# Response products two groups later, results over x2, and the scaling of x2 on VectorE

## The chip, the cores and the metric

One core of a Trainium2 chip runs the whole program. Its engines are TensorE (PE in the rows, its weight loads PEld), VectorE (DVE), ScalarE (ACT), GpSimd (POOL) and SyncE (SP). The metric is device microseconds of one launch. Before the change the median of three runs is 171.51 us (171.27 to 171.95).

## The reference

The input x has 128 sequences of 32 tokens and 128 features, f32. Four stages follow one another.

```
x  = rotate pairs of features by theta[b], phi[b]
x1 = LN(gelu(x Wi[e1] + bi[e1]) Wo[e1] + bo[e1] + x) * g[e1] + be[e1]     # 8 experts, hidden 512
x2 = LN(up(expert_e2(gelu(down x1)) + emb[e2]) + x1) * gamma + beta        # 16 domains, adapter of 32
strength[b] = sigmoid(relu(mean_s(x2[b]) w1' + b1) w2' + b2) * sigmoid(safety[b])
out = x2 + strength[b] * ((x2 basis) basis'[:, :32] resp_w' + resp_b + safety_bias)
```

`basis` comes from a Gram-Schmidt of U and V (32 columns each). The three products of the last line are folded into one 128x128 matrix M.

## The kernel before

The first stage, up to about 115 us, gathers the sequences by expert into 38 windows and runs the two large products of each; the Gram-Schmidt steps run beside it. The change does not touch it.

The second stage takes the 128 sequences in NQ = 8 groups of 16 sequences, so a group is 512 tokens, held as one tile of 128 partitions by 4 x 128 numbers. All five engines run programs of their own that are written out as loops over t, and each loop body calls one step for each of several groups. An engine works through its program in order; only semaphores tie the engines together. So the order of the calls in a loop body is the schedule. I call the work of one value of t a slot. In the kernel before, the steps of group k are:

- TensorE: `down(k)` in slot k-1, `expert(k)` and `up(k)` in slot k (`up` writes a PSUM bank UP[k%2], first four transposes of x1, then four products that need ScalarE's `eobd`), `back(k)` in slot k+2 (four transposes of y2 into bank 3), `gate(k)` in slot k+3 (the small product of the pooled sums), `response(k)` in slot k+3 right behind it (a bias product and four products with M, into bank 5 or 6), `strength(k)` in slot k+4.
- ScalarE: `hidden(k)` (a gelu), `spread(k)` (writes `eobd`) in slot k, `normalize(k)` (y2 from the PSUM bank) in slot k+1, `x2_T(k)` in slot k+2, `gate_h1(k)` in slot k+3, `gate_tanh(k)` in slot k+4.
- VectorE: `statistics(k)` and `variance(k)` in slot k, `pool_sum(k)` in slot k+3, `strengths(k)` and `finish(k)` in slot k+4. `finish` forms out = response * strength + x2.
- GpSimd: `rstd2(k)` in slot k (the power -0.5 at L318 and a product at L321), `scale_shift(k)` in slot k+1 (x2k = y2 * gamma at L329, + beta at L331), `store(k)` in slot k+4 (an indirect DMA that scatters the rows, L336).

Buffers close the loops: `up(i)` waits for `y2_done` of i-2, `response(i)` waits for `o_done` of i-2, `gate(i)` for the tanh of i-1, `normalize(k)` for the scaling and the transposes of k-2, `finish(k)` for the store of k-2 (oS has two buffers), `rstd2(i)` for the normalization of i-2 (ln2s has two).

Names in rows: `y` is y2 (or y1), `bank` a PSUM bank, `ln2s` the four rows of layer norm numbers of a group, `lnr` gamma and beta as rows, `stt_` the strengths, `stg` the tanh, `h` the hidden row of the gate, `rb` the bias row of the response.

## Time and profile before

| | |
|---|---|
| median of three runs | 171.51 us |
| the profiled execution | 170.61 us |
| its span in the trace | 168.6 us |
| PE busy | 148.9 us (88%) |
| DVE busy | 111.7 us (66%) |
| ACT busy | 108.6 us (64%) |
| POOL busy | 107.7 us (64%) |

The span is what the trace records between the first and the last instruction; 2.0 us of the profiled execution lie outside it. Shares are means over the whole span and mix the first stage with the second. For the second stage one reads stretches of it. PEclk is the granted TensorE clock as a share of 2.4 GHz: 1.00 is that level, 0.50 is 1.2 GHz.

### The profile page before, as it was taken

How to read it: one execution, taken by the hardware profiler on the slowest of the kernel's cores; microseconds unless marked ns; L12 is line 12 of the kernel's file. 1: busy time of each engine (PE TensorE's matmuls, PEld its weight loads, DVE VectorE, ACT ScalarE, POOL GpSimd, SP SyncE). 2: the span in 40 equal slices, each digit the busy share in tenths (PEclk: the TensorE clock that was granted, in tenths of full speed). 3: DMA queues.
4: the chain of work that ended last, by engine and by line, in shares of the span. 5: the costliest groups of instructions: out<-in, count | busy, mean ns of one | idle time of the engine just before them, and what ended most of it. 6: DMA issues, size and time to landing. Idle time of an engine off the chain costs nothing.

```text
span 168.6 us, 4339 instructions
## 1 busy us (share of the span) xinstructions
PE 148.9 (88%) x1217; PEld 138.3 (82%) x1217; DVE 111.7 (66%) x523; ACT 108.6 (64%) x333; POOL 107.7 (64%) x208
## 2 busy tenths in 40 slices
PE   6778799986999999999999999998999999962850
PEld 2467699976999999999999999986898999962850
DVE  0667757691788787878798887532348578693650
ACT  3045456852778888787888767655699889855310
POOL 5144127972677878797877772322259999999962
PEclk9999999997899999999999999999999999999555
DMA  4999236997383996454454443000000010111131
GB/s 101 380 378 377 95 107 196 307 298 288 88 291 124 226 203 193 130 147 136 116 166 128 124 123 77 6 0 4 0 0 4 2 63 28 41 62 62 62 120 67
DMA packets 14008, 22.43 MB, mean 133 GB/s; under 512 B 5865, under 2 KB 6306, under 8 KB 13858
## 3 DMA queue, kind: packets, MB, share of 16 engines
q1 hardware_dynamic: 11932, 16.39, 32.0%
q0 software_dynamic: 1584, 5.24, 9.1%
q10 hardware_dynamic: 470, 0.53, 1.1%
q8 instruction: 10, 0.16, 0.4%
q14 instruction: 12, 0.10, 0.2%
HBM read 17.16 MB, written 2.65 MB: 117 GB/s over the span
## 4 chain that ended last, share of the span: by engine, by line
PE 69%; DMA 10%; POOL 7%; DVE 5%; issue 3%; ACT 3%; POOLq 1%; ACTq 0%; SPq 0%
PE bank L841 20%; PE bank L859 20%; DMA wi<-in_l_w 7%; PE bank L987 4%; PE bank L973 4%; DMA xg<-in_x,gi 3%; PE bank L868 3%; PE bank L829 3%; POOL out L336 2%; PE bank L854 2%; POOL x2k L331 2%; PE bank L779 2%; PE bank L997 2%; PE bank L1021 2%; POOL x2k L329 1%
## 5 line engine op out<-in xcount | busy, mean ns | idle before, releaser
L434 ACT ACTIVATE hT<-bank,vecW 128x128 f32<-128x128 f32 x152 | 43.7, 371 | 5.4 <-PE bank L841 4.9
L841 PE MATMUL bank<-xT,wi 128*128 128x128 f32 x304 | 42.8, 286 | 2.9 <-DMA wi<-in_l_w 2.2
L859 PE MATMUL bank<-wo,hT 128*128 x304 | 43.1, 286 | 0.0
L841 PEld LDWEIGHTS bank<-xT,wi 128*128 128x128 f32 x304 | 39.3, 202 | 3.5 <-DMA wi<-in_l_w 2.3
L859 PEld LDWEIGHTS bank<-wo,hT 128*128 128x128 f32 x304 | 37.8, 195 | 0.5
L282 POOL TENSOR_TENSOR gsv<-Zp,phalf 64x1 f32<-64x1 f32 x32 | 22.9, 715 | 23.4 <-DVE Zp L649 23.2
L417 ACT ACTIVATE x1T<-bank,vecW 128x128 f32 x38 | 17.5, 460 | 14.9 <-PE bank L868 14.8
L294 POOL TENSOR_TENSOR rstd<-ve,mhalf 128x1 f32<-128x1 f32 x38 | 21.0, 553 | 3.2
L645 DVE BATCH_NORM_STATS2 bst<-bank 128x6 f32<-128x128 f32 x38 | 10.9, 288 | 11.4 <-PE bank L859 11.3
L614 DVE SCALAR_TENSOR_TENSOR xr<-xg,tr,xr 128x128 f32<-128x128 f32 x40 | 16.4, 422 | 0.6 <-ACT xr L377 0.6
L661 DVE TENSOR_SCALAR y<-bank,mv,rstd 128x128 f32<-128x128 f32 x38 | 15.1, 397 | 0.6 <-POOL rstd L294 0.6
L478 ACT ACTIVATE y<-bank,ln2s 128x128 f32<-128x128 f32 x32 | 12.0, 460 | 3.1 <-POOL ln2s L321 3.1
L291 POOL TENSOR_SCALAR ve<-mv 128x1 f32<-128x1 f32 x38 | 7.3, 193 | 10.4 <-DVE mv L652 10.4
L269 POOL DMA_INDIRECT xg<-in_x,gi x10 | 10.1, 1014 | 4.3 <-issue 1.6
L318 POOL TENSOR_TENSOR ln2s<-ln2s,mhalf 128x4 f32<-128x4 f32 x8 | 8.2, 1028 | 7.2 <-DVE ln2s L756 7.1
L744 DVE BATCH_NORM_STATS2 bst<-bank 128x6 f32<-128x128 f32 x32 | 7.1, 286 | 7.9 <-PE bank L987 7.5
L383 ACT ACTIVATE xT<-bank 128x512 f32<-128x512 f32 x10 | 6.0, 597 | 8.8 <-PE bank L829 8.8
L868 PE MATMUL bank<-cst,y 128*128 128x128 f32 x38 | 11.4, 300 | 0.1
L665 DVE TENSOR_SCALAR gsv<-gsv 64x1 f32<-64x1 f32 x32 | 4.7, 146 | 9.1 <-POOL gsv L282 6.2
L854 PE MATMUL bank<-cst,xT 128*128 128x128 f32 x38 | 10.6, 278 | 0.1
L331 POOL TENSOR_TENSOR x2k<-x2k,lnr 128x512 f32<-128x512 f32 x8 | 10.1, 1269 | 0.6
L1021 PEld LDWEIGHTS bank<-M,x2T 128*128 128x128 f32 x64 | 10.1, 225 | 0.3
(209 smaller groups left out, 296.8 us busy)
## 6 DMA issues: line engine op xcount, KB each, us to landing
wi<-in_l_w SPq DMA_DIRECT2D x38, 256.0 KB, 3.0
wo<-in_l_w SPq DMA_DIRECT2D x1, 2048.0 KB, 10.2
dW<-zeros SPq DMA_DIRECT2D x1, 2048.0 KB, 10.4
prm<-in_params SPq DMA_DIRECT2D x1, 852.5 KB, 5.7
dw_by_batch<-dG SPq DMA_DIRECT2D x1, 512.0 KB, 3.9
dW<-dw_by_batch SPq DMA_DIRECT2D x4, 128.0 KB
eobd<-zeros SPq DMA_DIRECT2D x1, 256.0 KB, 3.0
cst<-in_const_f ACTq DMA_DIRECT2D x1, 193.5 KB, 5.8
```

The lines of the kernel that those rows point to most:

```text
L282: pool.tensor_tensor(gsv[:, 0:1], Zp[:, w:w + 1], phalf[0:2 * A, :], ALU.pow)\
L294: pool.tensor_tensor(rstd[:, p:p + 1], ve[:, p:p + 1], mhalf[:, 0:1], ALU.pow)\
L331: pool.tensor_tensor(v, v, b2, ALU.add).then_inc(s["x2k_done"], 1)
L417: act.activation(x1T[:, :, bass.ds(at_w, Q * SO)], T1[:, 0:NP].rearrange("p (g k) -> p g k", g=G), ACT.Identity, scale=vecW[:, IC, w:w + 1 ...
L434: act.activation(hT[:, w % 2, c * NP:(c + 1) * NP], half(w, c), ACT.Gelu, bias=vecW[:, c, w:w + 1]).then_inc(s["gelu_done"], 1)
L614: dve.scalar_tensor_tensor(parts4(xr, k % 2)[:, :, o], parts4(xg, k)[:, :, i_], tr[:, k, c:c + 1], parts4(xr, k % 2)[:, :, o], ALU.mult, A ...
L661: dve.tensor_scalar(y1[:, u % NY, :], OT[u % 3][:, 0:NP], mv[:, u % 2, 0:1], rstd[:, u % 2:u % 2 + 1], ALU.subtract, ALU.mult).then_inc(s[ ...
L841: last = mm(half(w, c), wi[:, w % NWI, c * D:(c + 1) * D], xT[:, w, :], start=True, stop=True)
L854: mm(OT[w % 3][:, 0:NP], xT[:, w, :], ident, is_transpose=True, start=True, stop=False)
L859: last = mm(OT[w % 3][:, 0:NP], hT[:, w % 2, c * NP:(c + 1) * NP], wo[:, bass.ds(e, 1), c * D:(c + 1) * D].rearrange("p o d -> p (o d)"), ...
L868: pe.transpose(T1[:, 0:NP], y1[:, w % NY, :], ident).then_inc(s["y1T_done"], 1)
L1021: last = mm(z[:, g * D:(g + 1) * D], x2T[:, i % 2, g * D:(g + 1) * D], M[:, :], start=False, stop=(g == G - 1))
```

## The change

- `response(k)` runs on TensorE in slot k+5 (LAG = 5) and not in slot k+3, still behind `gate(k+2)`. The loop ends with slot 7, and what is left is written out by hand: the responses of groups 3 to 7 stand there.
- x2T and x2k have a buffer for each of the 8 groups, ln2s has 4. `x2_T` and GpSimd drop their waits for a free buffer.
- `finish(k)` writes its result over x2k of the group, so oS is gone, and with it the wait for the store of k-2. It runs in slot k+5, between `strengths` and `statistics`.
- The product with gamma (`scale(k)`) moves from GpSimd to VectorE, in slot k+1 behind `variance(k+1)`. GpSimd keeps `shift(k)`, the addition of beta; that of the last group is on VectorE too.
- GpSimd's stores stand in slot k+5, ahead of `rstd2`; those of groups 3 to 7 come behind all of its other work.

VectorE, the whole slot 6 in the kernel before. The rows begin with `pool_sum(3)`, and the response whose bank `finish(2)` reads was issued one slot earlier.

```order
L719 TENSOR_REDUCE pooled<-x2T 128x16 [waits h1_mm,x2T_done]
L726 SCALAR_TENSOR_TENSOR stt_<-stg,saf 128x1 [waits tanh_done]
L737 SCALAR_TENSOR_TENSOR oS<-bank5,stt_,x2k 128x512 [waits x2k_done,out_done0,z_done3,st_done]
L744 BN_STATS bst2<-bank2 128x6 [waits up_done]
L744 BN_STATS bst2<-bank2 128x6 x3
L748 BN_AGGR mv2<-bst2 128x2 [waits bst2_done,nmean2_done]
L748 BN_AGGR mv2<-bst2 128x2 [waits bst2_done] x3
L756 TENSOR_SCALAR ln2s<-mv2 128x4 [waits y2_done,mv2_done]
L757 TENSOR_SCALAR ln2s<-mv2 128x4
```

VectorE, the same slot in the changed kernel. L710 is `pool_sum`, L716 `strengths`, L726 `finish(1)`, L733 and L737 `statistics(6)`, L745 and L746 `variance(6)`, L755 `scale(5)`.

```order
L710 TENSOR_REDUCE pooled<-x2T 128x16 [waits h1_mm,x2T_done]
L716 SCALAR_TENSOR_TENSOR stt_<-stg,saf 128x1 [waits tanh_done]
L726 SCALAR_TENSOR_TENSOR x2k<-bank6,stt_,x2k 128x512 [waits x2k_done,z_done3,st_done]
L733 BN_STATS bst2<-bank2 128x6 [waits up_done]
L733 BN_STATS bst2<-bank2 128x6 x3
L737 BN_AGGR mv2<-bst2 128x2 [waits bst2_done,nmean2_done]
L737 BN_AGGR mv2<-bst2 128x2 [waits bst2_done] x3
L745 TENSOR_SCALAR ln2s<-mv2 128x4 [waits y2_done,mv2_done]
L746 TENSOR_SCALAR ln2s<-mv2 128x4
L755 TENSOR_TENSOR x2k<-y2,lnr 128x512 [waits y2_done]
```

The slot gained a product of 128x512, and its `finish` reads a response which TensorE issues in this slot, behind its `up` and `gate`.

TensorE, the last rows before, from `strength(5)` on. L1007 is `gate`, L1018 and L1021 `response`, L1027 `strength`, L997 `back`.

```order
L1027 MATMUL bank7<-prm,h1 128x1 [waits h1_done]
L997 MATMUL bank3<-cst,y2 128x128 [waits x2T_done,y2_done]
L997 MATMUL bank3<-cst,y2 128x128 x3
L1007 MATMUL bank7<-pooled,prm 128x16 [waits tanh_done,pool_done]
L1018 MATMUL bank5<-rb3,ones3 128x512 [waits o_done,x2T_done]
L1021 MATMUL bank5<-M,x2T 128x128 x4
L1027 MATMUL bank7<-prm,h1 128x1 [waits h1_done]
L1007 MATMUL bank7<-pooled,prm 128x16 [waits tanh_done,pool_done]
L1018 MATMUL bank6<-rb3,ones3 128x512 [waits o_done,x2T_done]
L1021 MATMUL bank6<-M,x2T 128x128 x4
L1027 MATMUL bank7<-prm,h1 128x1 [waits h1_done]
```

TensorE, the last rows of the changed kernel. L1017 is `back`, L1027 `gate`, L1038 and L1041 `response`, L1047 `strength`.

```order
L1017 MATMUL bank3<-cst,y2 128x128 [waits x2T_done,y2_done]
L1017 MATMUL bank3<-cst,y2 128x128 x3
L1027 MATMUL bank7<-pooled,prm 128x16 [waits tanh_done,pool_done]
L1038 MATMUL bank6<-rb3,ones3 128x512 [waits o_done,x2T_done]
L1041 MATMUL bank6<-M,x2T 128x128 x4
L1047 MATMUL bank7<-prm,h1 128x1 [waits h1_done]
L1038 MATMUL bank5<-rb3,ones3 128x512 [waits o_done,x2T_done]
L1041 MATMUL bank5<-M,x2T 128x128 x4
L1027 MATMUL bank7<-pooled,prm 128x16 [waits tanh_done,pool_done]
L1038 MATMUL bank6<-rb3,ones3 128x512 [waits o_done,x2T_done]
L1041 MATMUL bank6<-M,x2T 128x128 x4
L1047 MATMUL bank7<-prm,h1 128x1 [waits h1_done]
```

Before, two gates, two responses and two strengths stood behind the last `back`; now two gates, three responses and two strengths, with `response(6)` ahead of `gate(7)`.

GpSimd, the last rows before. L318 and L321 are `rstd2(7)`, L329 and L331 `scale_shift`, L336 a store.

```order
L336 DMA out_0<-oS,row_i 1024x512 [waits o_done]
L318 TENSOR_TENSOR ln2s<-ln2s,mhalf 128x4 [waits ve2_done,y2_done]
L321 TENSOR_TENSOR ln2s<-ln2s 128x4 [waits rstd2_done,nmean2_done]
L329 TENSOR_TENSOR x2k<-y2,lnr 128x512 [waits o_done,y2_done]
L331 TENSOR_TENSOR x2k<-x2k,lnr 128x512 [waits x2k_a]
L336 DMA out_0<-oS,row_i 1024x512 [waits o_done]
L329 TENSOR_TENSOR x2k<-y2,lnr 128x512 [waits o_done,y2_done]
L331 TENSOR_TENSOR x2k<-x2k,lnr 128x512 [waits x2k_a]
L336 DMA out_0<-oS,row_i 1024x512 [waits o_done] x3
```

GpSimd, the last rows of the changed kernel. L317 and L320 are `rstd2`, L325 is `shift`, L330 a store.

```order
L330 DMA out_0<-x2k,row_i 1024x512 [waits o_done]
L317 TENSOR_TENSOR ln2s<-ln2s,mhalf 128x4 [waits ve2_done,y2_done]
L320 TENSOR_TENSOR ln2s<-ln2s 128x4 [waits rstd2_done,nmean2_done]
L325 TENSOR_TENSOR x2k<-x2k,lnr 128x512 [waits x2k_a]
L330 DMA out_0<-x2k,row_i 1024x512 [waits o_done] x5
```

Behind the last `rstd2`, two products, one addition and the store between them are gone (the additions and the product of group 7 are VectorE's now); five stores stand together at the end.

```diff
--- before.py
+++ after.py
@@ -20,7 +20,8 @@
     NSLOT = W * Q
     WP = -(-W // 4) * 4
     NP = 128
-    NK = 4
+    NL = 4
+    LAG = 5
     NY = 4
     NWI = 4
     G = 4
@@ -124,11 +125,11 @@
         hid = sb("hid", [NP, 2, H * S])
         eobd = sb("eobd", [NP, G, H, Q, SO])
         bst2, mv2 = sb("bst2", [NP, G, 6]), sb("mv2", [NP, 2, G, 2])
-        ln2s = sb("ln2s", [NP, 2, 4, G])
+        ln2s = sb("ln2s", [NP, NL, 4, G])
         y2 = sb("y2", [NP, 2, TQ])
         lnr = sb("lnr", [NP, 2, D])
-        x2T = sb("x2T", [D, 2, TQ])
-        x2k = sb("x2k", [NP, NK, TQ])
+        x2T = sb("x2T", [D, NQ, TQ])
+        x2k = sb("x2k", [NP, NQ, TQ])
 
         tt_s = sb("tt_s", [A, 2, A])
         uo_t, ur, vo = sb("uo_t", [A, D]), sb("ur", [A, A]), sb("vo", [D, A])
...
@@ -305,28 +305,22 @@
                     pool.wait_ge(s["diag_done"], 1)
                     pool.tensor_tensor(gsv[:, 6:7], gsv[:, 5:6], phalf[0:2 * A, :], ALU.pow).then_inc(s["dpow_done"], 1)
 
-            g2 = lnr[:, 0, :].rearrange("p (o d) -> p o d", o=1).broadcast_to([NP, G, D])
             b2 = lnr[:, 1, :].rearrange("p (o d) -> p o d", o=1).broadcast_to([NP, G, D])
             pool.wait_ge(s["ld_rows"], 16 * 2)
             pool.wait_ge(s["sorted_done"], 1)
 
             def rstd2(i):
 
-                p = i % 2
-                after(pool, "y2_done", i - 1)
+                p = i % NL
+                after(pool, "y2_done", i - NL + 1)
                 pool.wait_ge(s["ve2_done"], i + 1)
                 pool.tensor_tensor(ln2s[:, p, 1, :], ln2s[:, p, 0, :], mhalf[:, :], ALU.pow).then_inc(s["rstd2_done"], 1)
                 pool.wait_ge(s["nmean2_done"], i + 1)
                 pool.wait_ge(s["rstd2_done"], i + 1)
                 pool.tensor_tensor(ln2s[:, p, 3, :], ln2s[:, p, 2, :], ln2s[:, p, 1, :], ALU.mult).then_inc(s["nmr2_done"], 1)
 
-            def scale_shift(k):
-                p = k % 2
-
-                pool.wait_ge(s["y2_done"], k + 1)
-                after(pool, "o_done", k - NK + 1)
-                v = x2k[:, k % NK, :].rearrange("p (g d) -> p g d", g=G)
-                pool.tensor_tensor(v, y2[:, p, :].rearrange("p (g d) -> p g d", g=G), g2, ALU.mult).then_inc(s["x2k_a"], 1)
+            def shift(k):
+                v = x2k[:, k, :].rearrange("p (g d) -> p g d", g=G)
                 pool.wait_ge(s["x2k_a"], k + 1)
                 pool.tensor_tensor(v, v, b2, ALU.add).then_inc(s["x2k_done"], 1)
 
@@ -334,16 +328,16 @@
 
                 pool.wait_ge(s["o_done"], k + 1)
                 pool.indirect_dma_start(out_rows, bass.IndirectOffsetOnAxis(row_i[:, k:k + 1], 0),
-                                        oS[:, k % 2, :], None).then_inc(s[f"out_done{k % 2}"], 16)
-
-
-            for t in range(NQ + 4):
-                if 0 <= t - 4 < NQ:
-                    store(t - 4)
-                if 0 <= t < NQ:
-                    rstd2(t)
-                if 0 <= t - 1 < NQ:
-                    scale_shift(t - 1)
+                                        x2k[:, k, :], None).then_inc(s["out_done"], 16)
+
+            for t in range(NQ):
+                if t >= LAG:
+                    store(t - LAG)
+                rstd2(t)
+                if t >= 1:
+                    shift(t - 1)
+            for k in range(NQ - LAG, NQ):
+                store(k)
 
         def parts4(t, k):
 
@@ -470,22 +464,19 @@
 
             def normalize(k):
 
-                p = k % 2
+                p, r = k % 2, k % NL
                 act.wait_ge(s["nmr2_done"], k + 1)
                 after(act, "y2T_done", k - 1)
                 after(act, "x2k_a", k - 1)
                 for g in range(G):
                     last = act.activation(y2[:, p, g * D:(g + 1) * D], UP[p][:, g * D:(g + 1) * D], ACT.Identity,
-                                          scale=ln2s[:, p, 1, g:g + 1], bias=ln2s[:, p, 3, g:g + 1])
+                                          scale=ln2s[:, r, 1, g:g + 1], bias=ln2s[:, r, 3, g:g + 1])
                 last.then_inc(s["y2_done"], 1)
 
             def x2_T(k):
 
-                p = k % 2
                 act.wait_ge(s["y2T_done"], k + 1)
-                after(act, "z_done3", k - 1)
-                after(act, "pool_done", k - 1)
-                act.activation(x2T[:, p, :], bk[3][:, :], ACT.Identity, scale=lnc[:, 0:1], bias=lnc[:, 1:2])\
+                act.activation(x2T[:, k, :], bk[3][:, :], ACT.Identity, scale=lnc[:, 0:1], bias=lnc[:, 1:2])\
                    .then_inc(s["x2T_done"], 1)
 
 
@@ -716,14 +707,13 @@
                 p = k % 2
                 dve.wait_ge(s["x2T_done"], k + 1)
                 after(dve, "h1_mm", k - 1)
-                dve.reduce_sum(pooled[:, p, :], x2T[:, p, :].rearrange("p (g b o) -> p b g o", g=G, o=SO), axis=AX.XY)\
+                dve.reduce_sum(pooled[:, p, :], x2T[:, k, :].rearrange("p (g b o) -> p b g o", g=G, o=SO), axis=AX.XY)\
                    .then_inc(s["pool_done"], 1)
 
             def strengths(k):
-                p = k % 2
                 dve.wait_ge(s["tanh_done"], k + 1)
 
-                dve.scalar_tensor_tensor(stt_[:, p:p + 1], stg[:, :], 1.0, saf[:, 0, k:k + 1], ALU.add, ALU.mult)\
+                dve.scalar_tensor_tensor(stt_[:, k:k + 1], stg[:, :], 1.0, saf[:, 0, k:k + 1], ALU.add, ALU.mult)\
                    .then_inc(s["st_done"], 1)
 
             def finish(k):
@@ -731,10 +721,9 @@
                 p = k % 2
                 dve.wait_ge(s["st_done"], k + 1)
                 dve.wait_ge(s["z_done3"], k + 1)
-                dve.wait_ge(s["x2k_done"], k + 1)
-
-                after(dve, f"out_done{p}", 16 * (k // 2))
-                dve.scalar_tensor_tensor(oS[:, p, :], Z3[p][:, :], stt_[:, p:p + 1], x2k[:, k % NK, :], ALU.mult, ALU.add)\
+                dve.wait_ge(s["x2k_done"], min(k + 1, NQ - 1))
+
+                dve.scalar_tensor_tensor(x2k[:, k, :], Z3[p][:, :], stt_[:, k:k + 1], x2k[:, k, :], ALU.mult, ALU.add)\
                    .then_inc(s["o_done"], 1)
 
             def statistics(i):
@@ -750,24 +739,55 @@
 
             def variance(i):
 
-                p = i % 2
+                p, r = i % 2, i % NL
                 dve.wait_ge(s["mv2_done"], i + 1)
-                after(dve, "y2_done", i - 1)
-                dve.tensor_scalar(ln2s[:, p, 0, :], mv2[:, p, :, 1], EPS2, None, ALU.add).then_inc(s["ve2_done"], 1)
-                dve.tensor_scalar(ln2s[:, p, 2, :], mv2[:, p, :, 0], -1.0, None, ALU.mult).then_inc(s["nmean2_done"], 1)
-
-
-            for t in range(NQ + 4):
-                if 0 <= t - 3 < NQ:
+                after(dve, "y2_done", i - NL + 1)
+                dve.tensor_scalar(ln2s[:, r, 0, :], mv2[:, p, :, 1], EPS2, None, ALU.add).then_inc(s["ve2_done"], 1)
+                dve.tensor_scalar(ln2s[:, r, 2, :], mv2[:, p, :, 0], -1.0, None, ALU.mult).then_inc(s["nmean2_done"], 1)
+
+
+            g2 = lnr[:, 0, :].rearrange("p (o d) -> p o d", o=1).broadcast_to([NP, G, D])
+            dve.wait_ge(s["ld_rows"], 16 * 2)
+
+            def scale(k):
+
+                dve.wait_ge(s["y2_done"], k + 1)
+                dve.tensor_tensor(x2k[:, k, :].rearrange("p (g d) -> p g d", g=G),
+                                  y2[:, k % 2, :].rearrange("p (g d) -> p g d", g=G), g2, ALU.mult).then_inc(s["x2k_a"], 1)
+
+            def shift(k):
+                v = x2k[:, k, :].rearrange("p (g d) -> p g d", g=G)
+                dve.wait_ge(s["x2k_a"], k + 1)
+                dve.tensor_tensor(v, v, lnr[:, 1, :].rearrange("p (o d) -> p o d", o=1).broadcast_to([NP, G, D]), ALU.add)\
+                   .then_inc(s["shift_done"], 1)
+                dve.wait_ge(s["shift_done"], 1)
+
+            for t in range(NQ):
+                if t >= 3:
                     pool_sum(t - 3)
-                if 0 <= t - 4 < NQ:
+                if t >= 4:
                     strengths(t - 4)
-                if 0 <= t - 4 < NQ:
-                    finish(t - 4)
-                if 0 <= t < NQ:
-                    statistics(t)
-                if 0 <= t < NQ:
-                    variance(t)
+                if t >= LAG:
+                    finish(t - LAG)
+                statistics(t)
+                variance(t)
+                if t >= 1:
+                    scale(t - 1)
+            z = NQ - 1
+            pool_sum(z - 2)
+            strengths(z - 3)
+            finish(z - 4)
+            pool_sum(z - 1)
+            scale(z)
+            shift(z)
+            strengths(z - 2)
+            finish(z - 3)
+            pool_sum(z)
+            finish(z - 2)
+            strengths(z - 1)
+            finish(z - 1)
+            strengths(z)
+            finish(z)
 
         @block.tensor
         def _(pe):
...
@@ -1028,25 +1048,40 @@
                    start=True, stop=True).then_inc(s["st_mm"], 1)
 
 
-            for t in range(-1, NQ + 4):
+            for t in range(-1, NQ):
                 if t == 1:
                     turn(W - 1)
-                if 0 <= t < NQ:
+                if t >= 0:
                     expert(t)
-                if 0 <= t + 1 < NQ:
+                if t + 1 < NQ:
                     down(t + 1)
                 if t < 1:
                     turn(W - 2 + t)
-                if 0 <= t - 4 < NQ:
+                if t >= 4:
                     strength(t - 4)
-                if 0 <= t - 2 < NQ:
+                if t >= 2:
                     back(t - 2)
-                if 0 <= t < NQ:
+                if t >= 0:
                     up(t)
-                if 0 <= t - 3 < NQ:
+                if t >= 3:
                     gate(t - 3)
-                if 0 <= t - 3 < NQ:
-                    response(t - 3)
+                if t >= LAG:
+                    response(t - LAG)
+            z = NQ - 1
+            response(z - 4)
+            strength(z - 3)
+            back(z - 1)
+            gate(z - 2)
+            response(z - 3)
+            strength(z - 2)
+            back(z)
+            gate(z - 1)
+            response(z - 2)
+            strength(z - 1)
+            response(z - 1)
+            gate(z)
+            response(z)
+            strength(z)
 
 
 def kernel(**inputs):
```

## Rows read from the trace of the kernel before

**Rows 1.** Busy time by stretch: stretch, us, busy us and instructions per engine, PEclk, DMA.

```profile
148.00:156.00 8.00, 3.54 (x30) 3.24 (x29) 4.99 (x14) 4.72 (x13) 7.35 (x9) 1.00 0.17 66
156.00:163.00 7.00, 6.21 (x30) 5.88 (x30) 4.11 (x6) 1.93 (x5) 6.27 (x6) 0.52 0.18 69
```

**Rows 2.** Chain of waits from 150 us: start us, us, what.

```profile
151.83 1.05 POOL out L336
152.91 1.06 POOL ln2s L318
...
162.20 0.96 POOL out L336
```

**Rows 3.** Timeline of PE: start us, us, instructions, count, idle before.

```profile
129.23 0.29 PE L1007 MATMUL bank<-pooled,prm 128*128 128x16 f32 x2
129.37 0.38 PE L1018 MATMUL bank<-rb,ones 128*128 128x512 bf16 x1
...
130.48 0.22 PE L971 MATMUL bank<-in_group,brow 128*128 128x128 bf16 x1
...
135.14 0.22 PE L971 MATMUL bank<-in_group,brow 128*128 128x128 bf16 x1
...
148.10 1.05 PE L1021 MATMUL bank<-M,x2T 128*128 128x128 f32 x8
...
150.70 0.66 PE L997 MATMUL bank<-cst,y 128*128 128x128 f32 x4 [1.43 <-ACT y L478]
...
155.90 0.79 PE L997 MATMUL bank<-cst,y 128*128 128x128 f32 x4 [3.03 <-ACT y L478]
...
157.15 1.92 PE L1021 MATMUL bank<-M,x2T 128*128 128x128 f32 x8
```

**Rows 4.** Timeline of ACT.

```profile
127.09 1.09 ACT L463 ACTIVATE eobd<-bank 32x128 f32<-32x128 f32 x4
...
129.56 0.37 ACT L448 ACTIVATE h<-bank,prm 128x128 f32<-128x128 f32 x1 [0.32 <-PE bank L1007]
129.83 1.50 ACT L478 ACTIVATE y<-bank,ln2s 128x128 f32<-128x128 f32 x4
...
151.39 0.78 ACT L488 ACTIVATE x2T<-bank,prm 128x512 f32<-128x512 f32 x1 [0.59 <-PE bank L997]
```

**Rows 5.** Timeline of DVE, one slot.

```profile
137.69 0.16 DVE L726 SCALAR_TENSOR_TENSOR stt_<-stg,saf 128x1 f32<-128x1 f32 x1 [0.98 <-ACT stg L455]
137.88 0.75 DVE L737 SCALAR_TENSOR_TENSOR oS<-bank,stt_,x2k 128x512 f32<-128x512 f32 x1
138.75 0.89 DVE L744 BATCH_NORM_STATS2 bst<-bank 128x6 f32<-128x128 f32 x4
...
139.96 0.17 DVE L756 TENSOR_SCALAR ln2s<-mv 128x4 f32<-128x4 f32 x1
140.03 1.25 DVE L757 TENSOR_SCALAR ln2s<-mv 128x4 f32<-128x4 f32 x1
141.19 0.67 DVE L719 TENSOR_REDUCE pooled<-x2T 128x16 f32<-128x512 f32 x1
```

**Rows 6.** Timeline of POOL.

```profile
137.30 1.04 POOL L318 TENSOR_TENSOR ln2s<-ln2s,mhalf 128x4 f32<-128x4 f32 x1
...
139.98 1.27 POOL L331 TENSOR_TENSOR x2k<-x2k,lnr 128x512 f32<-128x512 f32 x1
...
164.79 0.95 POOL L336 DMA_INDIRECT out<-oS,row_i  x1 [1.63 <-DVE oS L737]
```

**Rows 7.** DVE groups by line and shape up to 120 us: busy us, mean ns.

```profile
L518 DVE TENSOR_TENSOR bo_rest<-prm,bo 24x128 f32<-24x128 f32 x1 | 0.3, 279 | 0.0
```

**Rows 8.** Line 282 on POOL, ns min/median/max; one instance, and DVE's line 614 beside it.

```profile
L282 POOL TENSOR_TENSOR gsv<-Zp,phalf x32: 576/758/772, 19.3 to 96.5; 64x1 f32<-64x1 f32 x32
...
89.98 0.76 POOL L282 TENSOR_TENSOR gsv<-Zp,phalf 64x1 f32<-64x1 f32 x1 [0.48 <-DVE Zp L649]
...
89.91 0.42 DVE L614 SCALAR_TENSOR_TENSOR xr<-xg,tr,xr 128x128 f32<-128x128 f32 x1
```

14 lines of the change are left out of this document (6 added, 8 removed).

## Prediction, made before the changed kernel ran

> **What bounds the kernel now.** I read the busy time by stretch first. From 148 to 156 us TensorE works 3.54 of 8.00 us while GpSimd works 7.35, and from 156 to 163 TensorE runs at a granted clock of 0.52 [rows 1]. The chain of waits names the same engine from about 150 us on: store, power, store, with GpSimd's work end to end, up to the store at 162.20 [rows 2]. Before that TensorE sets the pace: the slots of groups 4 and 5 begin at 130.48 and 135.14, 4.66 us apart, and no row between them shows idle time [rows 3]. So there are two regimes. Up to 148 us the slots are TensorE's, of which the response takes 1.11 us (129.37 to 130.48) [rows 3]; then GpSimd is late. Its power for group 7 could start at 150.4, when VectorE's variance of that group is written, but starts at 152.91, behind a store of 1.05 [rows 2]; `back(7)` therefore finds its input only at 155.90, after 3.03 us of idle TensorE [rows 3]. The last store starts at 164.79 [rows 6], 3.81 us ahead of the end of the span of 168.6.
>
> **The change, slots 0 to 4.** Nothing before 115 us moves. Slots 3 and 4 lose their response, 1.11 us each. What is late next is ScalarE. Its own round runs from `spread(3)` at 127.09 over TensorE's `up` and gate to the hidden row at 129.56 and to `normalize`, which starts at 129.83 and takes 1.50: 131.33 [rows 4], so 4.24 us, or 4.15 with the overlap of neighbours. So a slot without a response costs about 4.15 and not 4.66 - 1.11 = 3.55. `gate(0)` was at 129.23 [rows 3]; I take 129.3, because VectorE's new product may hold back the power of group 1 a little (below). Then `gate(1)` is at 133.45 and `gate(2)` at 137.6.
>
> **The new product on VectorE.** No row shows a VectorE product of 128x512 with both inputs in SBUF. From below, 128 numbers take 0.279 [rows 7]; from above, GpSimd takes 1.27 for the same size [rows 6]. Nearest are VectorE's two passes over 512 numbers, `finish` at 0.75 (one input in PSUM) and the sum at 0.67 [rows 5]. I take 0.68, 0.65 with the overlap of neighbours.
>
> **Slots 5 to 7: a new ring.** In these slots `finish(t-5)` stands ahead of `statistics(t)` and reads a response that TensorE issues in the same slot behind `gate(t-3)`, and the next gate needs a `pool_sum` that stands behind `scale`. So the round is gate 0.14 (129.23 to 129.37), response 1.11 [rows 3], `finish` to `statistics` 0.87 (137.88 to 138.75), `statistics` to the variance 1.21 (to 139.96), the two short instructions 0.15, `scale` 0.65, `pool_sum` 0.67 [rows 5], two handovers 0.05: 4.85 us. TensorE's own work is 4.66, so the ring is 0.2 longer. `gate(3)` comes at 137.6 + 4.85 = 142.45 and `gate(4)` at 147.3.
>
> **Contention of VectorE and GpSimd.** L757 began at 140.03 beside GpSimd's addition of 139.98 and took 1.25 us, to the addition's end [rows 5, 6]; elsewhere it takes 0.15. So a wide GpSimd operation holds such VectorE instructions to its end. In the new order GpSimd's addition starts when `scale` ends and lies beside `pool_sum`, which is not held (0.67, beginning inside the addition that ends at 141.25), and beside `strengths`, which may be held up to 1.1 us. But `finish` behind it waits for the response anyway, 1.25 us after the gate, so this costs nothing in the slots. The power is another matter. `strengths` at 137.69 took 0.16 while GpSimd's power ran from 137.30 for 1.04 [rows 5, 6]: it was not held. The other way round, the small power of L282 takes 0.576 at least and 0.758 in the middle, and the longer ones lie beside VectorE's L614 [rows 8]. So I take it that `scale` holds the power back until it has ended, which then ends 0.85 later. That is hidden: `normalize(t)` has to wait for the gate of the next slot anyway, and its numbers are there within 0.1 us of that.
>
> The Trainium skill, "SBUF — State Buffer", section "SBUF: two separate sides", says that the port pair shared by the two engines is an exclusive lock for a whole instruction, and that a VectorE instruction with two SBUF inputs contends only with a GpSimd operation that reads SBUF. The wide addition agrees with it (1.25 us); the power, which reads SBUF too, does not (0.16). By the rule `scale` would wait for a whole power wherever the power starts first, which is the third case below.
>
> **The drain, walked through.** Fast clock, from `gate(4)` at 147.3. TensorE: `response(2)` to 148.55, `response(3)` to 149.65, `strength(4)`, `back(6)` to 150.45. VectorE: `finish(2)` from 148.6, `statistics(7)` 149.47, variance 150.68, `scale(6)` to 151.5, `pool_sum(5)` to 152.15. GpSimd: the power of group 7 ends at 152.4 and the product at 152.6; before, 152.91 + 1.06 + 0.3 = 154.3. ScalarE: hidden row of group 5 at 152.5, `normalize(7)` 152.8 to 154.3, which was 154.34 to 155.85 before. TensorE: `back(7)` to 154.8, `x2_T(7)` to 155.6 (0.78 [rows 4]). VectorE from 154.35: `scale(7)`, `shift(7)`, `strengths(5)`, `finish(4)` (0.68 + 0.68 + 0.2 + 0.75, with handovers) to 156.75; `pool_sum(7)` to 157.35, `finish(5)` to 158.05. TensorE: `response(6)` needs the bank that `finish(4)` frees, so 156.8 to 157.9, `gate(7)` to 158.05, `response(7)`, which needs `finish(5)`, to 159.2, `strength(7)` to 159.5. Tanh to 159.8, `strengths(7)` to 160.0, `finish(7)` to 160.8, store at 161.05 (before, 0.28 passed from the end of the last `finish` to its store). GpSimd has issued the other stores by then: those of groups 3 to 6 need about 1.1 us each, and the last becomes free at about 160.4. With 3.81 us from the store to the end the span is 164.9, against 168.6: 3.7 us less. The gone wait for an output buffer (0.6 us before the last `finish`) is in that, since what is late there now is TensorE. With the 2.0 us outside the span the profiled time would be 166.9; the median stood 0.9 above the profiled time (171.51 against 170.61), so I say 167.8.
>
> **The rivals.**
> *The clock falls in the drain.* It fell at about 156 behind 3.03 us of idle TensorE; behind 1.43 us it did not [rows 3]. The new drain has one gap of 1.75 us (150.45 to 152.2), between the two, then 0.6 and 0.6. At 1.2 GHz the eight matmuls of a response take 1.92 instead of 1.05 [rows 3], with the bias product 1.1 more each. Two responses stand on the end's path, with a gate and a strength: 2.2 + 0.3 = 2.5. Time 170.3.
> *A ring dearer by a fraction.* GpSimd and VectorE meet in more places than I see, or `scale` takes over 1 us, or `normalize` becomes late: 1.1 us in each of the slots 5, 6 and 7 gives 167.8 + 3.3 = 171.1, with the clock kept. Nor is it excluded that ScalarE and not the response limits all slots from 3 on, which ends in the same place.
> *Slower: `scale` waits for the power.* If the power (1.04) holds the product as the wide addition holds L757, each of the slots 5, 6 and 7 grows by 1.1, since only `scale` stands between the variance and the next `pool_sum`. That alone eats 3.3 of the 3.7. It makes the ring 5.95 against 4.66 of TensorE's work, so TensorE gets gaps of 1.3 in each slot and a longer one in the drain, and the half clock adds 2.5: 173.6. It decides from some 1.2 us per slot on, or from 1.1 with the clock lost. For it speaks the 1.25 of L757, against it the 0.16 of `strengths` beside a power [rows 5, 6]. It also needs the power to start first, and the product is ready about 0.1 us earlier.
>
> **How the numbers follow.** The forecast 0.60; the clock 0.17; the dearer ring 0.12; slower 0.11. About 0.5% (0.9 us) is what a measurement of this kernel can tell from no change, so faster means under 170.65. Faster: 0.60 and most of the clock's case, 0.12, so 0.72. Within 0.5%: the rest of it and the dearer ring, 0.17. Slower 0.11. The forecast's own range is 166.4 to 169.3: `scale` between its bounds moves three slots and the drain by -0.4 to +0.6 each, the slot of ScalarE by 0.15. With the clock's case and most of the dearer ring it goes to 171.2.
>
> **What would show it.** PE in slots 3 and 4: gates 4.15 apart; from slot 5 on 4.85. DVE: the product at 0.68, right behind the variance, not at 1.0 or more. POOL: no store between the last power and `back(7)`; `normalize(7)` at about 152.8. PEclk 1.00 up to the last response, which ends at about 159.2. The last store at 161. I am wrong if the gates in slots 5 to 7 stand over 5.5 us apart, or if the clock row shows 0.5 before 157 us.

## The result, and the profile of the changed kernel

The changed kernel takes 166.45 us (median of 4 runs, 164.96 to 166.82) against 171.49 for the kernel before (4 runs, 171.27 to 171.95): a ratio of 0.973, 95% interval 0.966 to 0.979. Run again beside the experiments it gave 167.36, ratio 0.979 (0.973 to 0.985). Medians are over all runs of a kernel; the ratios leave out the runs in the slower of the two states that executions show, and compare with runs of the kernel before made on the same chip. Forecast were 167.8 and a range of 166.4 to 171.2, so the measured time lies 0.05 inside the lower end.

The profiled execution took 166.47 us with a span of 163.7, so 4.9 less than the 168.6 of before. Not all of that is the change. The first grouped product of group 0 (line 971 before, 991 after) ends the first stage, which the change doesn't touch. It starts at 115.80 before, at 114.43 in this profile, and at 115.80 again in the second profile of the same changed kernel, whose span is 165.1. So 1.4 of the 4.9 us is a first stage that differs from execution to execution. From that product to the end of the span it is 52.8 us before and 49.3 in both profiles after: **the change is worth 3.5 us there**, 3.7 were forecast. All comparisons below cut the time at two more places: the time from that product to `gate(4)` ("slots"), and from `gate(4)` to the start of the last store ("drain"). Before, these are 31.94 (115.80 to 147.74) and 17.05 (147.74 to 164.79); after, 31.70 and 13.84. Nearly the whole gain lies in the drain.

TensorE in the profile of the changed kernel (start us, us, instruction, count, idle before). Line 1027 is `gate`, 1017 `back`, 1038 and 1041 `response`.

```profile
128.10 0.29 PE L1027 MATMUL bank<-pooled,prm 128*128 128x16 f32 x2
...
132.20 0.29 PE L1027 MATMUL bank<-pooled,prm 128*128 128x16 f32 x2
...
136.30 0.29 PE L1027 MATMUL bank<-pooled,prm 128*128 128x16 f32 x2
...
141.17 0.40 PE L1027 MATMUL bank<-pooled,prm 128*128 128x16 f32 x2
...
146.13 0.40 PE L1027 MATMUL bank<-pooled,prm 128*128 128x16 f32 x2 [0.17 <-DVE pooled L710]
...
151.09 0.40 PE L1027 MATMUL bank<-pooled,prm 128*128 128x16 f32 x2 [1.73 <-DVE pooled L710]
...
153.34 0.66 PE L1017 MATMUL bank<-cst,y 128*128 128x128 f32 x4 [0.62 <-ACT y L472]
153.83 0.29 PE L1027 MATMUL bank<-pooled,prm 128*128 128x16 f32 x2
...
155.78 0.38 PE L1038 MATMUL bank<-rb,ones 128*128 128x512 bf16 x1 [0.27 <-DVE x2k L726]
```

The gates stand 4.10, 4.10, 4.87, 4.96 and 4.96 apart (before 4.66, and 4.52 for the last [rows 3]). Up to 146 us TensorE stands idle only in pieces of about 0.25 us, each ahead of a `back` that waits for ScalarE's `normalize`; the longer pieces come behind that, and `back(7)` waits 0.62 where it waited 3.03 [rows 3]. The stretches of [rows 1], after:

```profile
148.00:156.00 8.00, 5.38 (x45) 4.84 (x44) 6.94 (x21) 4.57 (x12) 4.97 (x6) 1.00 0.17 66
156.00:163.00 7.00, 2.41 (x22) 2.30 (x20) 2.61 (x6) 0.63 (x2) 3.75 (x4) 0.83 0.39 150
```

From 148 to 156 GpSimd works 4.97 us instead of 7.35, TensorE 5.38 instead of 3.54, and VectorE 6.94 instead of 4.99: the work went from GpSimd to VectorE, and TensorE got its inputs earlier. After 156 the granted clock is 0.83, not 0.52, and it is 1.00 up to the end of the last response at 158.3. The slot of VectorE that answers to [rows 5] (755 is `scale`, 710 `pool_sum`, 716 `strengths`, 726 `finish`, 733 `statistics`):

```profile
142.78 0.75 DVE L726 SCALAR_TENSOR_TENSOR x2k<-bank,stt_,x2k 128x512 f32<-128x512 f32 x1 [1.60 <-issue]
143.45 0.88 DVE L733 BATCH_NORM_STATS2 bst<-bank 128x6 f32<-128x128 f32 x4
...
144.79 0.69 DVE L755 TENSOR_TENSOR x2k<-y,lnr 128x512 f32<-128x512 f32 x1
145.39 0.68 DVE L710 TENSOR_REDUCE pooled<-x2T 128x16 f32<-128x512 f32 x1
145.99 0.15 DVE L716 SCALAR_TENSOR_TENSOR stt_<-stg,saf 128x1 f32<-128x1 f32 x1
147.74 0.75 DVE L726 SCALAR_TENSOR_TENSOR x2k<-bank,stt_,x2k 128x512 f32<-128x512 f32 x1 [1.60 <-issue]
```

The new product takes 0.69. The ring can be read off: `finish` at 142.78, `gate(4)` at 146.13, the next `finish` at 147.74, 4.96 us after the first, and 1.60 of it is VectorE waiting for the response. The row puts this wait down to "issue"; the response ended at 147.64 (146.59 + 1.05), 0.10 ahead of the `finish`. GpSimd, answering to [rows 6]:

```profile
144.97 1.41 POOL L317 TENSOR_TENSOR ln2s<-ln2s,mhalf 128x4 f32<-128x4 f32 x1
...
146.68 1.26 POOL L325 TENSOR_TENSOR x2k<-x2k,lnr 128x512 f32<-128x512 f32 x1
...
159.97 0.96 POOL L330 DMA_INDIRECT out<-x2k,row_i  x1 [0.56 <-DVE x2k L726]
```

The power beside `scale` takes 1.41, against 1.04. The last store starts 3.73 ahead of the end of the span (before 3.81). The end of the chain of waits, against [rows 2]:

```profile
151.79 1.50 ACT y L472 x4
...
153.32 0.70 DVE x2k L755
...
154.04 0.70 DVE x2k L761
...
154.88 0.76 DVE x2k L726
...
156.15 0.74 PE bank L1041 x7
...
158.44 0.96 POOL out L330
```

From 151.79 the chain goes through `normalize(7)`, `scale(7)`, `shift(7)`, `finish(4)` and a response. No power stands on it, and of the stores only the last three (157.18, 158.44 and 159.97).

### The profile page after: what moved, and what is told of

It reads as the page before. It is cut to its first block and busy times, and to the rows that moved or that the text cites. A ratio compares the mean times of both kernels' runs of the same rounds, so it can differ in the third digit from the quotient of the medians.

```text
span 163.7 us, 4319 instructions
## 1 busy us (share of the span) xinstructions
PE 146.5 (89%) x1217; PEld 135.0 (82%) x1217; DVE 112.6 (69%) x532; ACT 107.9 (66%) x333; POOL 98.1 (60%) x199
## 5 line engine op out<-in xcount | busy, mean ns | idle before, releaser
L861 PE MATMUL bank<-xT,wi 128*128 128x128 f32 x304 | 42.3, 284 | 2.5 <-DMA wi<-in_l_w 1.7
L879 PE MATMUL bank<-wo,hT 128*128 x304 | 42.6, 283 | 0.0
L861 PEld LDWEIGHTS bank<-xT,wi 128*128 128x128 f32 x304 | 38.7, 199 | 3.1 <-DMA wi<-in_l_w 1.9
L317 POOL TENSOR_TENSOR ln2s<-ln2s,mhalf 128x4 f32<-128x4 f32 x8 | 10.3, 1282 | 9.7 <-DVE ln2s L745 9.4
L330 POOL DMA_INDIRECT out<-x2k,row_i x8 | 8.0, 1001 | 7.2 <-DVE x2k L726 6.7
L733 DVE BATCH_NORM_STATS2 bst<-bank 128x6 f32<-128x128 f32 x32 | 7.1, 285 | 7.2 <-PE bank L1007 7.2
L457 ACT ACTIVATE eobd<-bank 32x128 f32<-32x128 f32 x32 | 8.5, 266 | 2.0 <-PE bank L993 1.7
```

The source lines that it names most:

```text
L861: last = mm(half(w, c), wi[:, w % NWI, c * D:(c + 1) * D], xT[:, w, :], start=True, stop=True)
L879: last = mm(OT[w % 3][:, 0:NP], hT[:, w % 2, c * NP:(c + 1) * NP], wo[:, bass.ds(e, 1), c * D:(c + 1) * D].rearrange("p o d -> p (o d)"), ...
```

## The experiments

Theory A, the prediction's: the gain is GpSimd's queue, relieved by moving the product. Slots without a response give some more, and the new order of VectorE (`scale` ahead of the `pool_sum` that the gate waits for) gives a part back. The rivals: the gain comes from the later products and stores, or from TensorE's clock, which fell in the drain of before, or from the output buffers. All kernels are cut at the same places. They ran on four chips, each beside its own runs of the kernel before:

| kernel | ratio to before (95%) | slots | drain | sum |
|---|---|---|---|---|
| before | 1 | 31.94 | 17.05 | 48.99 |
| changed | 0.973 (0.966 to 0.979) | 31.70 | 13.84 | 45.54 |
| lag_only | 0.998 (0.994 to 1.002) | 30.87 | 16.95 | 47.82 |
| scale_only | 0.981 (0.975 to 0.986) | 32.20 | 12.70 | 44.90 |
| before_warm | 1.000 (0.997 to 1.003) | 31.93 | 17.03 | 48.96 |
| two_out | 0.986 (0.979 to 0.994) | 31.74 | 15.11 | 46.85 |
| no_lag | 0.976 (0.969 to 0.982) | 32.18 | 13.55 | 45.73 |
| shift_pool | 0.973 (0.966 to 0.980) | 31.73 | 14.29 | 46.02 |
| shift_pool_warm | 0.976 (0.969 to 0.983) | 31.72 | 13.43 | 45.15 |
| sum_first | 0.973 (0.968 to 0.978) | 31.09 | 14.14 | 45.23 |
| sum_first_warm | 0.959 (0.951 to 0.967) | 31.09 | 13.31 | 44.40 |
| no_lag_sum | 0.959 (0.952 to 0.967) | 32.20 | 11.47 | 43.67 |
| stats_first | 0.979 (0.971 to 0.986) | 32.18 | 14.52 | 46.70 |

The three time columns are of one profile each, in us, so they show where time lies; the ratios decide what is faster. The changed kernel's second profile has 31.72 and 13.86. The ratios hold the first stage too, and that moves by itself: the two lowest, 0.959, stand for about 7 us each, of which the profiles show 4.6 and 5.3 behind the first stage.

**One part alone.** `scale_only` is the kernel before with only the product moved to VectorE, `lag_only` the changed kernel with the product, and the addition of group 7, on GpSimd again. The edit of `scale_only`, on VectorE and on GpSimd:

```diff
                 if 0 <= t < NQ:
                     variance(t)
+                if 0 <= t - 1 < NQ:
+                    scale(t - 1)
...
-                pool.tensor_tensor(v, y2[:, p, :].rearrange("p (g d) -> p g d", g=G), g2, ALU.mult).then_inc(s["x2k_a"], 1)
```

> The kernel before with the product by gamma on VectorE alone: no lag, oS kept, stores where they were. Theory A (GpSimd's queue was what was late, the later responses are only moved from slots 3 and 4 to the drain): GpSimd's work per slot falls from 5.2 to 3.9 us, normalize(7) starts at about 151.5 instead of 154.3, back(7) at 153, gate(7) at 155, last store at about 158.2 instead of 164.8, so about 165 us, as fast as the changed kernel or 1 to 3 us faster. Theory B (the lag is what pays, since the slots are TensorE's): the slots stay at 4.66 and only GpSimd's lateness goes, 169 to 170 us.

Measured: 166.59 us. This one edit gives what the whole change gives. The slots grow by 0.26, the drain shrinks by 4.35. GpSimd and TensorE in its profile (1002 is `back`, 1012 `gate`):

```profile
150.09 1.05 POOL L317 TENSOR_TENSOR ln2s<-ln2s,mhalf 128x4 f32<-128x4 f32 x1
...
153.82 0.66 PE L1002 MATMUL bank<-cst,y 128*128 128x128 f32 x4 [0.62 <-ACT y L472]
...
155.14 0.40 PE L1012 MATMUL bank<-pooled,prm 128*128 128x16 f32 x2 [0.67 <-DVE pooled L713]
```

The power of group 7 starts at 150.09 instead of 152.91. The time is as expected for theory A in kind but not in size: about 165 us and a last store at 158.2 were expected, it starts at 160.80. `back(7)` came at 153.82 instead of 153, and then each gate of the drain waits 0.5 to 0.7 for a `pool_sum` that stands behind `scale`; `gate(7)` comes at 157.29 instead of 155.

The product took something else away with it. In the kernel before it also held VectorE: the first instruction of `variance(7)`, at 149.15, took 1.20 us, to the end of GpSimd's product of 149.06 (1.26), and takes 0.17 here. No run separates the two effects, but the rows of before name the queue: the variance was written at 150.4, and the power started only at 152.91, directly behind a store.

`lag_only`:

```diff
+                pool.tensor_tensor(v, y2[:, k % 2, :].rearrange("p (g d) -> p g d", g=G), g2, ALU.mult).then_inc(s["x2k_a"], 1)
...
+            shift(NQ - 1)
             for k in range(NQ - LAG, NQ):
                 store(k)
...
-                if t >= 1:
-                    scale(t - 1)
...
-            scale(z)
-            shift(z)
```

> The changed kernel with both products and additions of x2k back on GpSimd (that of group 7 too). Theory A: slots of 4.66 since VectorE's ring is shorter by 0.65, normalize(7) in time, but GpSimd's five last stores stand behind its arithmetic of groups 6 and 7, which ends at about 156.8 in the changed kernel's frame; five stores of 1.1 us follow, the last at 161.3 instead of 160.0: 167.5 to 168 us, 1 to 1.5 us slower than the changed kernel. Theory B: no slower than the changed kernel, 166 to 166.5.

Measured: 169.76 us, the same as before within 0.6%; the 167.5 to 168 expected was missed. GpSimd and ScalarE in its profile:

```profile
151.16 1.06 POOL L333 DMA_INDIRECT out<-x2k,row_i  x1 [0.16 <-DVE ln2s L749]
152.24 1.04 POOL L318 TENSOR_TENSOR ln2s<-ln2s,mhalf 128x4 f32<-128x4 f32 x1
...
153.66 1.50 ACT L476 ACTIVATE y<-bank,ln2s 128x128 f32<-128x128 f32 x4 [1.13 <-POOL ln2s L321]
...
164.09 0.96 POOL L333 DMA_INDIRECT out<-x2k,row_i  x1 [0.30 <-issue]
```

The slots are 1.07 shorter, two responses' worth of what ScalarE's round leaves (2 times 4.66 - 4.11). But a store still stands ahead of the last power (151.16), `normalize(7)` waits 1.13 for it, and the last five stores leave GpSimd back to back: the drain is as long as before, 16.95. I had expected the power to come out ahead of the store here; it doesn't, since GpSimd with both passes needs 5.2 us per group and the slot only 4.53 to 4.66. So the gain is the product's, not the lag's. The 1.2 us by which this profile is shorter behind the first stage (47.82 against 48.99) do not show in the ten runs, whose ratio is 0.998.

**The changed kernel again**, beside `scale_only`, `lag_only` and `sum_first`.

> The changed kernel once more, as the measure for the three beside it, and to see how far the first stage (up to the first expert product at about 118 us) moves from one execution to the next. Both theories: 166.5 us, last store about 13.8 us behind gate(4). If the 1.4 us by which the first stage of the changed kernel ended earlier is the change's, it is there again; if it is the dip of the granted clock at 40 us, it comes and goes with that dip.

Measured: 167.36, with the same 49.3 us behind the first stage. Its granted clock falls between 8 and 26 us of the span, in the first stage. The same dip is in the profiles of `sum_first_warm` and `before_warm`, so it belongs to no version.

**The clock.** `before_warm` adds products of zeros in the idle time of TensorE in the drain of before, so that its clock stays.

```diff
                 if 0 <= t - 3 < NQ:
                     response(t - 3)
+                if t >= NQ - 1:
+                    keep_warm({7: 1, 8: 3}.get(t, 0))
```

> The kernel before with four products of zeros on TensorE in its two long idle stretches of the drain (one ahead of strength(4), three ahead of strength(5)), in a bank that is free by then; it computes the same. Theory A: the clock stays at 1.00, but GpSimd's queue sets the drain and the last finish waits for the store of group 5 anyway, so the end moves by less than 0.5 us. Theory B (part of the changed kernel's gain is the clock, which in the kernel before was at half in the drain): 1.5 to 2.5 us less.

Measured: 170.70 against 170.66. The clock row stays at full speed through the drain, and nothing is gained: the last store starts 17.03 us after `gate(4)`, against 17.05. The end of it in VectorE and GpSimd:

```profile
160.14 0.75 DVE L737 SCALAR_TENSOR_TENSOR oS<-bank,stt_,x2k 128x512 f32<-128x512 f32 x1 [0.54 <-DMA out<-oS,row_i]
...
163.95 0.75 DVE L737 SCALAR_TENSOR_TENSOR oS<-bank,stt_,x2k 128x512 f32<-128x512 f32 x1 [2.99 <-DMA out<-oS,row_i]
...
161.08 1.01 POOL L336 DMA_INDIRECT out<-oS,row_i  x1 [0.16 <-DVE oS L737]
...
164.97 0.95 POOL L336 DMA_INDIRECT out<-oS,row_i  x1 [1.62 <-DVE oS L737]
```

The last `finish` now waits 2.99 for its output buffer where it waited 0.62. So the half clock of the drain of before, 0.52 in [rows 1], was free: GpSimd's queue, and behind it two output buffers whose stores it issues late, set that end. The run does not say what the clock is worth where queue and buffers are out of the way; `sum_first_warm` below does.

**The buffers.** `two_out` is the changed kernel with results written to two buffers, as before.

```diff
-                dve.scalar_tensor_tensor(x2k[:, k, :], Z3[p][:, :], stt_[:, k:k + 1], x2k[:, k, :], ALU.mult, ALU.add)\
+                after(dve, f"out_done{p}", 16 * (k // 2))
+                dve.scalar_tensor_tensor(oS[:, p, :], Z3[p][:, :], stt_[:, k:k + 1], x2k[:, k, :], ALU.mult, ALU.add)\
```

> The changed kernel with its results in two buffers again (oS, and finish(k) waits for the store of k-2), all else as changed. Theory A (writing over x2 is what lets the stores stand together at the end): finish(6) waits for store(4), issued at 155.9 in the changed kernel's frame and landing 2.8 us later, and finish(7) for store(5), so the last store comes 1 to 1.5 us later. Theory B (the wait for a buffer was hidden before and is hidden now): nothing, within 0.3 us.

Measured: 168.90; the drain is 1.27 longer. TensorE and VectorE (1029 is `gate`, 1043 `response`, 728 `finish`):

```profile
153.24 0.40 PE L1029 MATMUL bank<-pooled,prm 128*128 128x16 f32 x2 [1.73 <-DVE pooled L712]
...
153.70 1.40 PE L1043 MATMUL bank<-M,x2T 128*128 128x128 f32 x8
...
160.97 0.75 DVE L728 SCALAR_TENSOR_TENSOR oS<-bank,stt_,x2k 128x512 f32<-128x512 f32 x1 [1.65 <-PE bank L1043]
...
162.36 0.75 DVE L728 SCALAR_TENSOR_TENSOR oS<-bank,stt_,x2k 128x512 f32<-128x512 f32 x1 [0.58 <-DMA out<-oS,row_i]
```

Two things make up the 1.27. The first is the clock. It fell inside the response of 153.70 (1.40 instead of 1.05), before any `finish` had to wait for a buffer, and behind the same 1.73 us of idle TensorE as in the changed kernel, where it stayed. `gate(7)` comes 11.21 behind `gate(4)` instead of 10.75. The second is the buffers. `finish(6)` starts at 160.97, though its response had ended at 159.65: it waits for store 4, issued at 158.13, and a store of this profile lands 2.8 us after its issue. (The row names TensorE, whose next response happened to end at 160.90.) `finish(7)` waits 0.58 for store 5. From `gate(7)` to the last store it takes 3.90 instead of 3.09. So writing over x2 carries about 0.8 us once five stores stand at the end. With stores spread as before it carries less: `scale_only`, which keeps the two buffers, waits 0.36 for one.

**Without the lag.** `no_lag` is the changed kernel with the slots and the store order of before; `scale`, the buffers per group and the writing over x2 stay. The addition of group 7 goes back to GpSimd with it.

```diff
-                if t >= 4:
+                if 0 <= t - 4 < NQ:
                     strengths(t - 4)
-                if t >= LAG:
-                    finish(t - LAG)
...
+                    finish(t - 4)
...
-                if t >= LAG:
-                    response(t - LAG)
...
+                if 0 <= t - 3 < NQ:
+                    response(t - 3)
```

> The changed kernel with responses, finishes and stores back in their old slots (k+3, k+4, k+4), pool_sum at the head of the slot as before; product on VectorE, a buffer per group and results over x2 kept. It says what the first-named part of the change is worth by itself. Theory A (the product on VectorE carries the gain and the lag takes some back): scale_only needed 48.7 us from the first product of group 0 to the end, of which 0.36 was a wait for an output buffer; without it 48.2 to 48.5, against 49.3 in the changed kernel: about 165.5 us. Theory B (lag and free buffers pay together): 49.5 or more.

Measured: 165.40 (6 runs), not distinguishable from the changed kernel. Its profile has 49.5 us behind the first stage where 48.2 to 48.5 was expected; 49.5 or more was the rival's figure, that lag and free buffers pay together. TensorE at its end:

```profile
154.55 0.40 PE L1011 MATMUL bank<-pooled,prm 128*128 128x16 f32 x2 [0.67 <-DVE pooled L709]
155.01 1.05 PE L1025 MATMUL bank<-M,x2T 128*128 128x128 f32 x8
156.77 0.39 PE L1011 MATMUL bank<-pooled,prm 128*128 128x16 f32 x2 [0.59 <-DVE pooled L709]
157.39 1.92 PE L1025 MATMUL bank<-M,x2T 128*128 128x128 f32 x8
```

The last response ran at the half clock, 1.92 instead of 1.05. With the 0.87 taken out the profile would come to 48.6, near the 48.7 of `scale_only`, which has nearly the same gaps and kept its clock. What the lag is worth by itself is therefore about nothing, and its sign stays open: it takes 0.5 from the slots, and gives 0.3 back in the drain as measured, or 1.2 if the clock had stayed.

**The ring.** `sum_first` lets VectorE sum group t - 2 ahead of `scale(t-1)`, instead of group t - 3 at the head of the next slot.

```diff
-                if t >= 3:
-                    pool_sum(t - 3)
...
                 variance(t)
+                if t >= 2:
+                    pool_sum(t - 2)
                 if t >= 1:
                     scale(t - 1)
```

> The changed kernel with pool_sum(t-2) ahead of scale(t-1) on VectorE, at the end of the slot before, instead of behind it. If the ring gate, response, finish, statistics, variance, scale, pool_sum sets slots 5 to 7 (4.87 and 4.96 us measured), it loses 0.65 and TensorE's 4.66 takes over; the power is no longer held back either (1.01 us and not 1.4), since the product starts 0.6 later. About 0.9 us less in the slots and up to 0.5 in the drain: 165.0 to 165.5. If something else sets those slots, the time stays at 166.4.

Measured: 165.21. TensorE and the clock:

```profile
139.69 0.29 PE L1026 MATMUL bank<-pooled,prm 128*128 128x16 f32 x2
...
144.22 0.29 PE L1026 MATMUL bank<-pooled,prm 128*128 128x16 f32 x2
...
148.48 0.40 PE L1026 MATMUL bank<-pooled,prm 128*128 128x16 f32 x2 [1.13 <-DVE pooled L710]
...
150.90 1.12 PE L1016 MATMUL bank<-cst,y 128*128 128x128 f32 x4 [0.79 <-ACT y L472]
...
152.47 1.73 PE L1040 MATMUL bank<-M,x2T 128*128 128x128 f32 x8
```

The gates are 4.66 and 4.53 apart again, TensorE's own pace: the ring of 4.96 was the place of `scale`, and it cost 0.6 us up to `gate(4)` (31.70 to 31.09). The drain gives 0.3 of it back, since between 150.9 and 154 TensorE runs at the half clock (1.12 and 1.73 for what takes 0.66 and 1.05), behind 1.13 and 0.79 us without work. Expected were 0.9 less in the slots and up to 0.5 less in the drain, so the time was met (165.0 to 165.5) with a smaller gain than the working had. By the ratios the two orders can't be told apart: 0.973 (0.968 to 0.978) against the 0.979 (0.973 to 0.985) of the changed kernel beside it.

**The ring, with the clock kept.** `sum_first_warm` adds one product of zeros behind `back(6)` and a shorter one ahead of `back(7)`.

```diff
             back(z - 1)
+            keep_warm(1)
             gate(z - 2)
...
             strength(z - 2)
+            mm(bk[0][:, 0:384], zeros[:, 0:NP], zeros[:, 0:384], start=True, stop=True)
             back(z)
```

> pool_sum ahead of scale as in the kernel sum_first, with two products of zeros in TensorE's idle stretches of the drain, ahead of gate(5) and ahead of back(7). In sum_first gate(4) came 0.6 us earlier than in the changed kernel but the end only 0.3, with TensorE at half clock for some 3 us of the drain. Theory A (the clock ate the rest): the granted clock stays at 1.00 and from gate(4) to the last store it takes 13.0 to 13.4 us instead of 14.1; from the first product of group 0 to the end 48.0 to 48.4. Theory B (the drain is bound elsewhere): 48.9 as before.

Measured: 164.05, ratio 0.959, and the drain 13.31 instead of 14.14. In its profile the same stretch reads:

```profile
148.94 1.02 PE L798 MATMUL bank<-zeros 128*128 128x512 f32 x2
150.23 0.40 PE L1026 MATMUL bank<-pooled,prm 128*128 128x16 f32 x2 [0.27 <-DVE pooled L710]
...
153.51 1.05 PE L1040 MATMUL bank<-M,x2T 128*128 128x128 f32 x8
```

The same trick gave nothing in the kernel before. It pays here, as 13.0 to 13.4 in the drain was expected, because TensorE is now on the path of the end.

**The last addition.** `shift_pool` puts the addition of group 7 back on GpSimd, behind store 3.

```diff
             for k in range(NQ - LAG, NQ):
                 store(k)
+                if k == NQ - LAG:
+                    shift(NQ - 1)
...
-            shift(z)
```

> The changed kernel with the addition of beta for group 7 on GpSimd, between its stores 3 and 4, and no longer on VectorE. If only VectorE's queue counted, finish(4) and all behind it would come 0.7 us earlier. If a wide GpSimd operation holds VectorE instructions with two SBUF inputs, strengths(5) stands beside that addition and is held to its end, about 1.3 us behind scale(7): finish(4) comes 0.6 us later than in the changed kernel, and so does the end.

> The addition of group 7 on GpSimd as in the kernel shift_pool, with the same two products of zeros. There strengths(5) slipped in ahead of the addition and was not held, finish(4) came 0.88 us earlier behind scale(7), but TensorE fell to half clock and the end came 0.5 later. Theory A (VectorE's 0.7 us are worth something only with the clock): gate(4) to the last store 13.2 to 13.5 us, against 13.84 in the changed kernel. Theory B (the addition on VectorE costs nothing since TensorE's last three responses bound the drain): 13.7 or more.

Measured: 166.49, and 166.07 with the two products of zeros of `sum_first_warm`. The profile of the first has a drain of 14.29, 0.45 longer than the changed kernel's. About that was expected, but for another reason: `strengths(5)` was to be held by GpSimd's addition, and in both profiles it had slipped in just ahead (153.57 against 153.76 in the second) and took 0.15. What made the first drain longer is the clock. It fell, as in `two_out`, in the response behind the 1.73 us of idle TensorE, and from `gate(5)` to `gate(6)` it takes 3.15 instead of 2.74. So I read the second for what the addition costs. There the drain is 13.43 against 13.84, at the upper clock in both: as far as one profile of each shows, the 0.69 us of the addition on VectorE cost 0.4. The medians don't tell either from the changed kernel.

**A version built from the findings.** `no_lag_sum` has the product on VectorE, buffers per group, results over x2, the slots of before, and `pool_sum` ahead of `scale`.

```diff
-            for t in range(NQ):
-                if t >= 3:
-                    pool_sum(t - 3)
-                if t >= 4:
+            for t in range(NQ + 4):
+                if 0 <= t - 4 < NQ:
                     strengths(t - 4)
...
+                    finish(t - 4)
+                if t < NQ:
+                    statistics(t)
+                    variance(t)
+                if 0 <= t - 2 < NQ:
+                    pool_sum(t - 2)
+                if 0 <= t - 1 < NQ:
                     scale(t - 1)
```

> The product on VectorE, one buffer per group and results over x2 as changed, but responses, finishes and stores in their old slots (k+3, k+4, k+4), and pool_sum(t-2) ahead of scale(t-1). Theory A: from the first expert product of group 0 to the end of the span 48.7 us with the product alone; here gate(5) and gate(6) no longer stand behind scale(6) and scale(7), gate(7) comes 1 us earlier, and the wait of the last finish for an output buffer (0.36) goes: 47 to 47.6 us, so 163.5 to 165. Theory B (the lag is needed once the rest is there): over 49.

Measured: 165.04, ratio 0.959 (0.952 to 0.967), and 47.46 us behind the first stage, inside the 47 to 47.6 expected. The clock stays at full speed up to 162 us:

```profile
148.00:156.00 8.00, 6.10 (x52) 5.61 (x52) 7.44 (x21) 6.23 (x16) 6.45 (x7) 1.00 0.10 40
156.00:162.00 6.00, 2.21 (x19) 1.97 (x17) 2.46 (x5) 1.06 (x4) 3.49 (x4) 1.00 0.36 139
```

Against `no_lag`, which differs only in the place of `pool_sum`, the drain is 2.08 shorter: its gaps ahead of the gates are 0.48 and less instead of 0.67, and the last response takes 1.05 instead of 1.92 (0.87 of the 2.08). This kernel and `sum_first_warm` are the two best, 4.1% below before each; their intervals don't tell them apart.

**One that went wrong.** `stats_first` orders VectorE as statistics, variance, `pool_sum`, `strengths`, `finish`, `scale`, and lets GpSimd issue the power ahead of the store. All else is `no_lag_sum`, against which the edit is shown.

```diff
-                if 0 <= t - 4 < NQ:
-                    store(t - 4)
                 if t < NQ:
                     rstd2(t)
+                if 0 <= t - 4 < NQ:
+                    store(t - 4)
...
-                if 0 <= t - 4 < NQ:
-                    strengths(t - 4)
-                    finish(t - 4)
...
                 if 0 <= t - 2 < NQ:
                     pool_sum(t - 2)
+                if 0 <= t - 4 < NQ:
+                    strengths(t - 4)
+                    finish(t - 4)
```

> As no_lag_sum, but in each slot VectorE does statistics, variance and pool_sum first, then strengths and finish, then scale, and GpSimd its power ahead of its store. In no_lag_sum strengths(3) was held 1.1 us beside GpSimd's addition and statistics(7) began 1.2 us behind up(7). If that delay sets normalize(7), the drain shortens by 0.4 to 0.6 us: from the first product of group 0 to the end 46.9 to 47.1 us, 164.5 us. If ScalarE sets it (x2_T(6) and the hidden row of group 5 stand ahead of normalize(7)), 47.4 as there.

Measured: 167.45 where 164.5 was expected, and no gain over the changed kernel. VectorE, GpSimd and TensorE in its drain:

```profile
151.80 1.69 DVE L715 SCALAR_TENSOR_TENSOR stt_<-stg,saf 128x1 f32<-128x1 f32 x1
...
151.12 1.03 POOL L330 DMA_INDIRECT out<-x2k,row_i  x1 [0.48 <-DVE x2k L725]
152.19 1.27 POOL L325 TENSOR_TENSOR x2k<-x2k,lnr 128x512 f32<-128x512 f32 x1
...
157.56 0.58 PE L1011 MATMUL bank<-pooled,prm 128*128 128x16 f32 x2 [1.76 <-ACT stg L448]
```

`strengths`, a VectorE instruction over one number per partition, takes 1.69: it starts inside the store of 151.12 and ends when the addition of 152.19 does. It happens twice (1.69 and 1.68), and `gate(7)` then waits 1.76 for the tanh behind it. Behind that wait the last response ran at the half clock, 1.92 instead of 1.05. The earlier power that the order was made for did come: `normalize(7)` starts 3.78 behind `gate(4)`, against 4.14 in `no_lag_sum`. The held instructions and the clock ate it.

## Why the prediction was right, point by point

- **What bounds the end: right.** GpSimd's queue, not the clock, was named, and both tests agree: moving one product off it gives the whole gain, and keeping the clock gives none. The wait for an output buffer was put at 0.6, as read from [rows 3] and the chain; with TensorE at full clock it is 2.99. I had read it as a small extra wait. It was the next bound, hidden behind the slow clock. The sign "no store between the last power and `back(7)`" was not met: store 3 starts at 153.07, 0.27 ahead of `back(7)`. It held nothing up, since the power had ended at 151.34.
- **Slots 3 and 4: right, off by 0.05 each.** Two gates 4.10 apart, 4.15 were forecast. ScalarE's round limits them; `lag_only` has the same 4.11.
- **`gate(0)`: 0.2 late.** From group 0's first product it is 13.67 instead of 13.43; 0.07 was forecast. The powers of groups 1 and 2, beside which `scale` begins, take 1.45 and 1.56, and in these early slots nothing hides it.
- **`scale` at 0.68: right,** 0.68 or 0.69 each time.
- **The ring: right in its parts, 0.02 to 0.11 short.** 4.87, 4.96 and 4.96 against 4.85. `gate` itself is 0.40 here instead of 0.29. `sum_first` confirms what makes it: with `pool_sum` ahead of `scale` it is gone.
- **`scale` holds the power, the power does not hold `scale`: right in the two signs, wrong in how far.** In slots 5 to 7 `scale` starts 0.18 to 0.20 ahead of the power (144.79 against 144.97). The power's row does not begin behind `scale`. It runs 0.37 to 0.55 longer and ends 0.9 after `scale` (144.97 + 1.41 against 145.48; 0.85 was forecast), so the effect is as forecast. Where the power started first it did not hold the product: in the changed kernel itself `scale` started at 130.22 inside a power of 129.75 to 130.76 and took 0.69, in `no_lag_sum` at 147.03 inside one of 146.62 to 147.66 and took 0.68. The third rival, slower, needed the contrary.
- **`strengths` held up to 1.1 us: half right.** In slots 4 and 5 it took 0.87 and 0.94 beside the addition. From slot 6 on it took 0.15, since the longer power had pushed the addition behind it (145.99 against 146.68).
- **The drain: right to 0.1.** `gate(4)` to the last store 13.84, forecast 13.75 (147.3 to 161.05). `normalize(7)` lies 5.66 after `gate(4)`, forecast 5.5.
- **The clock: right in outcome, and that was luck.** I argued from gaps: 3.03 us of idle TensorE and it fell, 1.43 and it did not. In both profiles of the changed kernel it stayed behind 1.73. But `two_out` and `shift_pool` have the same work on TensorE up to there and the same gap of 1.73, and there it fell; in `sum_first` it fell behind 1.13 and 0.79. The length of a gap does not decide, and this order does not keep its clock by itself.
- **The clock's price: put too high.** The rival had 2.5 us for a fall in the drain, with the last two responses at the half clock. Where it fell in this order it came back before the last two responses, and cost 0.46 up to `gate(7)` in `two_out` and 0.86 of drain between `shift_pool` and `shift_pool_warm`.
- **The range.** `scale` between its bounds, -0.4 to +0.6 in three slots and the drain, would give 166.2 to 170.2 around 167.8, not 166.4 to 169.3. With the median at 166.45 the lower end was met by 0.05 us, and what brought the median there is not the change, as the next point says.
- **The 1.35 us between forecast and median.** 0.9 of them is the distance between the median and the profiled run of before, which I added and which did not recur (166.45 against 166.47). The other 0.4 is the first stage, 1.4 early in this profile, less 0.2 that the change fell short and 0.8 more outside the span (2.77 against 2.0). None of it is a larger gain by the change; the second series, at 167.36, is nearer the forecast.
- **What the steps credited to the lag.** The working gave 0.5 us per slot to the lag and took 0.2 per slot back for the ring. That is what happened up to `gate(4)`. What it did not ask is what the two responses cost that move from ahead of `gate(4)` to behind it: with `pool_sum` placed well, the drain is 11.47 without the lag and 13.31 with it, against 1.11 us won in the slots. Some 0.4 of that difference can be the addition of group 7, which is VectorE's only in the kernels with the lag.

On contention, the Trainium skill ("SBUF — State Buffer", section "SBUF: two separate sides") calls the shared port an exclusive lock for a whole instruction. The runs agree for GpSimd's wide addition, which held `strengths` 0.87, 0.94 and, behind a store, 1.69. They don't for the power where it starts first: `scale` at 130.22 took its 0.69 inside one, where by the rule it would have waited until 130.76. In slots 5 to 7 `scale` starts first, so that the rule gives what was measured there, a power that ends about a power's length behind `scale` (0.90), and not the ring of 5.95 of the third rival.

## What to carry to other kernels

When one engine's queue is late at the end, find the one instruction that another engine can take, and try it alone before reordering anything: here it gave all of the gain, and the reordering around it gave nothing that could be measured. Place the moved instruction behind what the next engine waits for, not ahead of it. In the profiles `pool_sum` ahead of `scale` is worth 2.0 us without the lag (0.87 of them a response that kept its clock), and with the lag 0.3, or 1.1 once the clock was kept up too; the ratios went from 0.976 and 0.973 to 0.959. Keeping TensorE's clock up is worth its products only if TensorE is on the path that sets the end: nothing in the kernel before, 0.8 us of drain in the tightened one.

## What the runs showed of the hardware that I had not expected

- A VectorE instruction of 0.15 us can be held for 1.69: over the rest of a store's issue on GpSimd and the whole wide addition behind it. Beside an addition alone it is held to its end at most (0.87, 0.94, 1.23).
- GpSimd's power over 128x4 takes 1.01 to 1.05 alone or beside VectorE's `pool_sum` (one input in SBUF), and 1.38 to 1.56 where a VectorE product with both inputs in SBUF starts just ahead of it. The product itself is not delayed in either order.
- TensorE's granted clock fell to its lower level behind idle times of 1.13 and 0.79 us in `sum_first` and behind 0.62, 0.67, 0.62, 0.67 and 0.59 in `no_lag`, and stayed at the upper behind 0.62, 0.66, 0.62, 0.67 and 0.52 in `scale_only`. Behind one idle time of 1.73, with the same work ahead of it, it stayed in two profiles (the changed kernel's) and fell in two (`two_out`, `shift_pool`). So one profile does not show that an order keeps its clock.
- In the first stage, which no kernel here changes, the clock falls in some executions and not in others (0.57 on average from 8 to 28 us in `after_again`, 1.00 in the first profile of the same kernel), and all that follows moves: the second stage starts between 113.1 and 117.2. The clock is not all of it. In the five profiles in which it stays at 1.00 up to 112 us the start still lies between 113.1 and 115.4; what moves it there is open. A single profile is then misleading by more than the change is worth; a mark at the end of that stage takes it out.
